# Layer 1 of a four-layer graph network summed transposed before its linear map, with the structure features of layer 2 as message columns

## The chip, the cores and the metric

The kernel runs on one core of one Trainium2 chip: TensorE (matmuls), VectorE, ScalarE, GpSimd, and SyncE, which here only issues DMAs. Each engine has its own instruction queue and works through it strictly in order; semaphores are the only tie between queues. The metric is device time in microseconds, the median of several executions. One further execution was profiled.

## The reference, cut to what matters

16 graphs, each with x (512 x 128) and a weighted adjacency `adj` (512 x 512, symmetric pattern but not symmetric values), go through four layers. Each layer takes `h = max(layernorm(x), 0)` and adds its result to x.

- Layer 0: `relu(D (A + I) D (h W0' + b0))`, with D from the row sums.
- Layer 1: `(D A D + alpha I) h W1' + b1`, D being the inverse square roots of the row sums. The sum over neighbours and the map with W1 are both linear, so either may come first.
- Layer 2: a convolution of 17 taps along the nodes; structure features `s = h w_se' + b_se` (3 numbers per node); a kernel `A2 = exp(-|s_n - s_m|^2)`, called `ker`; messages `msg = relu(h w_msg' + b_msg)`; the neighbour sum `A2 msg`; and a GRU of the convolution, the sum and h.
- Layer 3: attention with 4 heads over the neighbours, softmax masked by `adj > 0`.

## The kernel before, in words

Everything of one graph fits on chip. A graph is four tiles of 128 nodes (`T = 4`, `P = 128`, `N = 512`, `D = 128`). The program is a software pipeline without hardware loops: `turn(g)` is emitted for g from -2 to 19, and in one turn each engine does layers 0 and 1 for graph g+1, layer 2 for graphs g and g-1, and layer 3 for g-1 and g-2. The order of the calls inside each engine's `turn` is written by hand, and it is the order of execution on that engine. The eight PSUM banks are shared by hand too (`A_BANK` and so on): most waits of TensorE that look odd, as `turn_a(j=1)` waiting for `y1_ok`, guard the reuse of a bank.

f32 operands go to TensorE as they are in the layer sums, the transposes and the maps: each such matmul is two passes in the trace (`x2`). Where accuracy allows, operands are split into high and low parts in fp32r and multiplied three times (`split_mm`, lines 995 to 997): the convolution (26 pieces), the GRU, `do_conv1`, `do_s`.

What the change touches:

- Layer 1. TensorE transposes h (`turn_h(1)`), ScalarE copies it out, `linear(1)` maps it with W1, VectorE's `split1` makes `r0 = alpha lin + b1` and `g1 = D lin`, `aggregate(1)` sums over neighbours with 16 matmuls of 128 columns, `take_y1` scales, and `add1` adds the residual that GpSimd (`residual1`) has prepared.
- Structure features. `do_s` makes them as three 32-row groups from a padded weight; `square_s`, `do_sq` and `rest_sq` make minus the squared norm; `sides`, `sides_hi` and `rest_lr` form the two operands `left` and `right`, whose product in `do_dist` is the exponent of `ker`. Each of these works over 512 columns.
- `kernel_adj` multiplies `ker` by the transposed adjacency `aT`: block 0 on VectorE, blocks 1 to 3 on GpSimd. `do_nmp` needs all four, and is the neighbour sum of layer 2.
- GpSimd's `norm(i, q)` makes scale and shift of layer norm i by four small operations, one of them a power (line 516).
- Around these in the queues: `masks` (VectorE builds the attention masks), `do_head` and `do_all` (attention sums), `weigh_e`, `combine`, `total`, `fallback`, `finish` (their combination), `exponents`, `local_max`, `spread_max`.

SyncE's queue has, per turn, the store of an output, the fetch of the graph two ahead once its buffer is free, and the row transfers of the attention.

## Time and profile before

| | |
|---|---|
| median of 3 runs | 834.3 us (833.91 to 834.48) |
| profiled execution | 835.68 us |
| its span | 833.9 us |
| TensorE busy | 93% of the span |
| VectorE / ScalarE / GpSimd busy | 81% / 63% / 54% |
| mean granted clock of TensorE | 0.979 of full speed |

The span runs from the first to the last instruction; the execution's own time has a little more around it. A busy share is the time in which at least one instruction of the engine is under way. On TensorE durations overlap, since one matmul fills the array while another drains; the price of a piece is therefore the distance from its start to the start of what follows it.

### The profile page before, as it was taken

The numbers are of one execution on the slowest core, as the hardware profiler recorded it, in microseconds if no ns is written. First come the engines' busy times: TensorE is split into PE (matmuls) and PEld (weight loads), VectorE is DVE, ScalarE is ACT, GpSimd is POOL, SyncE is SP. The second block draws the span as 40 slices with busy tenths as digits, with TensorE's granted clock in tenths as the row PEclk, the third lists the DMA queues.
The fourth block names the chain that finished last, engine by engine and source line by source line (L and its number), as shares of the span: only waits on it lengthen the run. The fifth ranks groups of instructions, "written<-read, shape, count | busy, mean of one in ns | idle before, by whom it ended". The sixth has DMA issues, their size and how long they took to land. (4 is left out here: it accounts for less than half of the span.)

```text
span 833.9 us, 22329 instructions
## 1 busy us (share of the span) xinstructions
PE 771.4 (93%) x8104; PEld 689.5 (83%) x8104; DVE 677.1 (81%) x1569; ACT 523.4 (63%) x1140; POOL 453.9 (54%) x506
## 2 busy tenths in 40 slices
PE   3679999999999999999999999999999999999734
PEld 2568789899898989899898989899898989877624
DVE  1645769888988989888988989888988989887866
ACT  3364767666766767666766767666766767555321
POOL 2135354666657374656657474666557474645343
PEclk9899999999999999999999999999999999999957
DMA  6220111103021212103021212103021210101010
GB/s 178 64 64 1 64 52 65 53 16 108 8 76 53 77 52 78 52 19 110 4 77 52 77 53 77 53 18 110 3 78 51 79 52 15 52 15 52 15 51 26
DMA packets 39300, 45.90 MB, mean 55 GB/s; under 512 B 4245, under 2 KB 22616, under 8 KB 39064
## 3 DMA queue, kind: packets, MB, share of 16 engines
q1 hardware_dynamic: 39192, 44.48, 17.1%
q8 instruction: 65, 1.06, 0.5%
q14 instruction: 43, 0.35, 0.1%
HBM read 40.15 MB, written 4.33 MB: 53 GB/s over the span
## 5 line engine op out<-in xcount | busy, mean ns | idle before, releaser
L1769 DVE SCALAR_TENSOR_TENSOR S<-nei,hx,adj_on 128x512 bf16<-128x512 f32 x256 | 179.2, 760 | 0.3 <-PE psum L1329 0.3
L1094 PEld LDWEIGHTS psum<-g,aT 128*128 128x128 f32 x1024 | 119.2, 193 | 12.5 <-issue 12.5
L1094 PE MATMUL psum<-g,aT 128*128 128x128 f32 x1024 | 122.3, 278 | 1.5 <-DVE g L1574 1.5
L1329 PEld LDWEIGHTS psum<-gp,S 128*128 128x128 bf16 x3072 | 99.4, 98 | 25.1 <-issue 22.2
L1329 PE MATMUL psum<-gp,S 128*128 128x66 bf16 x3072 | 105.7, 194 | 15.1 <-DVE S L1769 14.3
L995 PE MATMUL psum<-c_hi,w_hi 128*128 128x258 f32 (+2 forms) x320 | 100.3, 313 | 0.6 <-DVE c_lo L1606 0.6
L997 PE MATMUL psum<-c_hi,w_lo 128*128 128x258 f32 (+2 forms) x320 | 95.7, 299 | 0.0
L996 PE MATMUL psum<-c_lo,w_hi 128*128 128x258 f32 (+2 forms) x320 | 95.3, 298 | 0.0
L516 POOL TENSOR_TENSOR ln_rs<-ln_ve,half_pow 128x4 f32<-128x4 f32 x64 | 91.1, 1423 | 0.0
L554 POOL TENSOR_TENSOR ker_kadj<-ker_kadj,aT 128x512 f32<-128x512 f32 x48 | 65.4, 1380 | 6.3 <-ACT ker_kadj L756 6.1
L575 POOL TENSOR_TENSOR gp<-gf,gp 128x1056 bf16<-128x1056 f32 x16 | 35.5, 2220 | 57.9 <-ACT gp L829 57.9
L595 POOL TENSOR_TENSOR fm<-ue,fm 128x512 f32<-128x512 f32 x16 | 19.5, 1218 | 84.4 <-DVE ue L1812 84.3
L996 PEld LDWEIGHTS psum<-c_lo,w_hi 128*128 128x128 f32 x320 | 60.4, 189 | 2.9
L995 PEld LDWEIGHTS psum<-c_hi,w_hi 128*128 128x128 f32 x320 | 60.6, 189 | 2.6 <-issue 0.9
L997 PEld LDWEIGHTS psum<-c_hi,w_lo 128*128 128x128 f32 x320 | 60.3, 188 | 2.0
L511 POOL TENSOR_TENSOR ln_ve<-ln_mv,eps_col 128x4 f32<-128x4 f32 x64 | 29.2, 456 | 58.5 <-DVE ln_mv L1527 48.9
L1185 PE MATMUL psum<-ker_kadj,left_f 128*128 128x512 f32 x128 | 58.6, 601 | 1.6 <-DVE c L1667 1.6
L656 ACT ACTIVATE h<-x,ln_nm,ln_rs 128x128 f32<-128x128 f32 x128 | 52.8, 491 | 8.7 <-POOL ln_nm L519 8.7
L541 POOL TENSOR_TENSOR g<-g,dmask 128x512 f32<-128x512 f32 x16 | 18.4, 1152 | 71.7 <-DVE g L1555 71.7
L842 ACT ACTIVATE sf<-psum 128x264 f32<-128x264 f32 x64 | 24.4, 381 | 51.4 <-PE psum L1329 51.2
L677 ACT ACTIVATE aT<-psum 128x512 f32<-128x512 f32 x64 | 37.6, 590 | 22.3 <-PE psum L1026 22.3
L1296 PE MATMUL psum<-gp,adj_on 128*128 128x132 bf16 x768 | 50.8, 221 | 0.0
(211 smaller groups left out, 2122.6 us busy)
## 6 DMA issues: line engine op xcount, KB each, us to landing
a_nat<-in_adj_dram SPq DMA_DIRECT2D x16, 1024.0 KB, 6.0
nei<-row_dram SPq DMA_DIRECT2D x64, 256.0 KB, 3.7
x_in<-in_x_dram SPq DMA_DIRECT2D x16, 256.0 KB, 6.2
out_dram<-fm SPq DMA_DIRECT2D x16, 256.0 KB, 2.6
ker_kadj<-in_L_gnn_conv_w_dram SPq DMA_DIRECT2D x1, 1088.0 KB
rz<-in_L_gnn_w_ih_dram SPq DMA_DIRECT2D x1, 384.0 KB
row_dram<-eh SPq DMA_DIRECT2D x16, 8.0 KB
gf<-in_L_gnn_w_hh_dram SPq DMA_DIRECT2D x1, 192.0 KB
```

Of the source, the lines that this page charges most:

```text
L516: pool.tensor_tensor(ln_rs[i][:, :], ln_ve[i][:, :], half_pow[:, 0:T], ALU.pow).then_inc(ln_rs_ok[i], 1)
L554: pool.tensor_tensor(kadj[:, j, :], ker[:, j % 2, :], aT[b][:, j, :], ALU.mult).then_inc(kadj_pool, 1)
L656: ins = act.activation(h[i][:, t, :], src[:, t, :], ACT.Relu, bias=ln_nm[i][:, t:t + 1], scale=ln_rs[i][:, t:t + 1])
L677: act.activation(aT[b][:, j, :], bank(A_BANK[j]), ACT.Copy).then_inc(aT_ok, 1)
L995: pe.matmul(dst, wh, mh, start=start, stop=False, skip_group_check=True)
L996: pe.matmul(dst, wh, ml, start=False, stop=False, skip_group_check=True)
L997: return pe.matmul(dst, wl, mh, start=False, stop=stop, skip_group_check=True)
L1094: ins = pe.matmul(bank(at)[:, t * P:(t + 1) * P], aT[b][:, j, t * P:(t + 1) * P], g[:, j, :], start=(j == 0), stop=(j == T - 1), skip_grou ...
L1185: ins = pe.matmul(bank(NMP_BANK), msg[:, j, :], kadj[:, j, :], start=(j == 0), stop=(j == T - 1), skip_group_check=True)
L1296: ins = pe.matmul(dst, adj_on[b][:, j, tn * P:(tn + 1) * P], gp[p][:, j, :, 1, :], start=(j == 0 and p == 0), stop=(j == T - 1 and p == 2) ...
L1329: ins = pe.matmul(dst, S[i % 2][:, j, tn * P:(tn + 1) * P], gp[p][:, j, i, :, :].rearrange("p s c -> p (s c)"), start=(j == 0 and p == 0), ...
L1769: ins = dve.scalar_tensor_tensor(out=S[i % 2][:, j, :], in0=nei[:, i, :], scalar=hx[:, j, D + i:D + i + 1], in1=adj_on[b][:, j, :], op0=AL ...
```

## The change

Layer 1 first sums over neighbours and then maps. `norm(1)` takes D into its scale and shift, so that `g1 = D h` comes directly from ScalarE. `aggregate1` has `g1` as weights and the columns of `aT` as the moving operand, so the sum comes out transposed, as the map needs it. The term alpha I stands in `diag`, the diagonal blocks of `aT` with `alpha * rowsum` added on the diagonal. `linear(1)` maps the result, and `add1` scales by D and adds `x1 + b1`. The structure features become three more columns of the message map; their squares and the split are made with nodes on partitions, and `turn_sides` transposes them. `exp` gets a scale of 2. `mxd` and `ones` span 128 rows. Both `adj` and x are fetched after the small loads at the start, x first. All four orders, the PSUM banks and the waits that follow from them are new.

```diff
 # SyncE
             def fetch(q, b):
+                sp.dma_start(x_in[b][:, :, :], x_v[q]).then_inc(x_loaded[b], 16)
                 sp.dma_start(a_nat[:, :, :], adj_v[q]).then_inc(a_loaded, 16)
-                sp.dma_start(x_in[b][:, :, :], x_v[q]).then_inc(x_loaded[b], 16)
 # GpSimd
+                if i == 1:
+                    rs = ln_rd
+                    pool.wait_ge(dis_ok, q + 1)
+                    pool.tensor_tensor(rs[:, :], ln_rs[i][:, :], dis[:, 1, :], ALU.mult).then_inc(ln_rd_ok, 1)
...
             def residual1(q):
-                pool.tensor_tensor(r0[:, :, :], r0[:, :, :], x1[:, :, :], ALU.add).then_inc(r1_ok, 1)
+                pool.tensor_tensor(x1b[:, :, :], x1[:, :, :], b1B[:, :].unsqueeze(1).broadcast_to([P, T, D]),
+                                   ALU.add).then_inc(x1b_ok, 1)
...
+                if there(g - 3):
+                    fallback(g - 3)
                     finish(g - 3)
...
                 if there(g - 2):
                     weigh_e(g - 2)
+                if there(g + 1):
+                    residual1(g + 1)
                     norm(1, g + 1)
+                if there(g + 2):
+                    norm(0, g + 2)
                 if there(g):
                     kernel_adj(g, 1)
                     kernel_adj(g, 2)
+                if first(g + 2):
+                    norm_powers()
+                if there(g):
                     kernel_adj(g, 3)
                 if there(g - 1):
                     weigh_f(g - 1)
-                if there(g - 2):
-                    fallback(g - 2)
 # ScalarE
+            def take_y1(q):
+                act.activation(y1T, bank(AGG_BANK[1]), ACT.Copy).then_inc(y1_ok, 1)
...
+                act.activation(left[0:K_SIDE, :], bank(SIDE_BANK)[0:K_SIDE, :], ACT.Copy).then_inc(lr_ok, 1)
+                act.activation(right[0:K_SIDE, :], bank(SIDE_BANK)[32:32 + K_SIDE, :], ACT.Copy).then_inc(lr_ok, 1)
...
+                if there(g - 2):
+                    take_head(g - 2, 3)
+                if there(g - 1):
+                    take_ei(g - 1)
+                if there(g):
+                    exps(g, 1)
+                if there(g + 2):
+                    degrees(g + 2)
+                if there(g + 1):
+                    norm(1, g + 1)
+                if there(g):
                     exps(g, 2)
+                    relu_msg(g)
...
 # TensorE
+            def aggregate1(q):
...
+                for j in range(T):
+                    lo, hi, w, last = j * P, (j + 1) * P, g1[:, j, :], j == T - 1
+                    pe.matmul(bank(at)[:, lo:hi], w, diag[:, j, :], start=(j == 0), stop=last, skip_group_check=True)
+                    if lo > 0:
+                        ins = pe.matmul(bank(at)[:, 0:lo], w, aT[b][:, j, 0:lo], start=False, stop=last,
+                                        skip_group_check=True)
+                    if hi < N:
+                        ins = pe.matmul(bank(at)[:, hi:N], w, aT[b][:, j, hi:N], start=False, stop=last,
+                                        skip_group_check=True)
+                ins.then_inc(agg1, 1)
...
+                for t in range(2):
+                    c = slice((2 * i + t) * P, (2 * i + t + 1) * P)
+                    ins = pe.matmul(bank(MSG_BANK[i])[:, t * (D + SE):(t + 1) * (D + SE)], hT2[q % 2][:, c], w_ms[:, :],
+                                    start=True, stop=True, skip_group_check=True)
...
+                for t in range(T):
+                    ins = pe.transpose(bank(SIDE_BANK)[0:48, t * P:(t + 1) * P], sides[:, t, 0:48].bitcast(F32), ident[:, :])
...
                 if there(g - 1):
                     do_nmp(g - 1)
                 if there(g):
-                    aggregate(1, g)
-                if first(g):
-                    turn_weights(2)
-                if there(g - 1):
+                    linear(1, g)
+                if there(g - 1):
+                    do_gru_h(g - 1, 0)
                     do_gru_hn(g - 1)
+                if there(g + 1):
+                    turn_a(g + 1, 1)
+                    turn_h(0, g + 1)
+                if there(g - 2):
+                    do_mean(g - 2)
+                if there(g - 1):
+                    do_gru_n(g - 1, 2)
...
+                if there(g + 1):
+                    aggregate1(g + 1)
 # VectorE
+            def diagonal(q):
+                for t in range(T):
+                    ins = dve.scalar_tensor_tensor(out=diag[:, t, :], in0=ident_alpha[:, :], scalar=degs[:, 1, t:t + 1],
+                                                   in1=aT[b][:, t, t * P:(t + 1) * P], op0=ALU.mult, op1=ALU.add)
...
             def add1(q):
+                for t in range(T):
+                    ins = dve.scalar_tensor_tensor(out=x2[b][:, t, :], in0=bank(LIN_BANK[1])[:, t * P:(t + 1) * P],
+                                                   scalar=dis[:, 1, t:t + 1], in1=x1b[:, t, :], op0=ALU.mult, op1=ALU.add)
...
+                dve.tensor_tensor(s_sq[:, :, :], v5[:, :, 1:V], v5[:, :, 1:V], ALU.mult).then_inc(s_sq_ok, 1)
...
+                dve.tensor_reduce(sq_sum[:, :], s_sq[:, :, :], AX.X, ALU.add).then_inc(sq_sum_ok, 1)
```

TensorE's new order after head 3 of graph g-2 is: `do_ei`, distances 1 and 2, seven convolution pieces, `turn_a(0)`, one piece, `do_guard`, distance 3, twelve pieces, `aggregate1(g+1)`; the next turn begins with `do_nmp(g)`. VectorE's new order ends a turn with `add0`, `adjacent`, `stats(1)`, `local_max`, two variances, `spread_max`, `combine`, `rest_sums`, `exponents`, `kernel_adj(g, 0)`, `weigh_f`, `total`, `conv_h`, `conv_a`, `conv_b`, `degree_sums(g+2)`, `weigh_e`, and begins the next with `isolated`, `masks` 0, `rest`, `split_conv`, `add1`, `split_n`.

## Rows read from the trace of the kernel before

**Rows 1.** The page's first part: busy time, share of the span, instructions of each engine.
```profile
PE 771.4 (93%) x8104; PEld 689.5 (83%) x8104; DVE 677.1 (81%) x1569; ACT 523.4 (63%) x1140; POOL 453.9 (54%) x506
```

**Rows 2.** Table by stretch: start:end, length, busy us of each engine, clock, DMA share.
```profile
core 0: us, PE busy (x) PEld busy (x) DVE busy (x) ACT busy (x) POOL busy (x), PEclk, DMA share, GB/s
0.00:75.55 75.55, 48.98 (x324) 44.49 (x325) 35.10 (x107) 36.64 (x72) 24.09 (x56) 0.95 0.29 85
396.75:443.58 46.83, 46.83 (x507) 42.20 (x505) 41.03 (x97) 32.24 (x72) 28.53 (x31) 1.00 0.19 58
```

**Rows 3.** List by time, TensorE, `do_nmp`: start, duration, instruction, waits.
```profile
75.55 3.60 PE L1185 MATMUL psum<-ker_kadj,left_f 128*128 128x512 f32 x8
...
396.75 3.67 PE L1185 MATMUL psum<-ker_kadj,left_f 128*128 128x512 f32 x8
...
767.90 3.67 PE L1185 MATMUL psum<-ker_kadj,left_f 128*128 128x512 f32 x8 [1.63 <-DVE c L1667]
```

**Rows 4.** List by time, TensorE, one turn: pieces and what starts after them.
```profile
390.42 0.28 PE L995 MATMUL psum<-xs_hi,w_hi 128*128 128x256 f32 x1
...
390.78 0.40 PE L1142 MATMUL psum<-right,left 128*128 128x512 f32 x1
391.02 0.28 PE L995 MATMUL psum<-xs_hi,w_hi 128*128 128x256 f32 x1
...
394.03 0.60 PE L1050 MATMUL psum<-ident,h_light 128*128 128x128 f32 x4
394.47 0.60 PE L1026 MATMUL psum<-ident,a_nat 128*128 128x128 f32 x4
...
400.26 3.73 PE L1094 MATMUL psum<-g,aT 128*128 128x128 f32 x32
403.75 0.47 PE L995 MATMUL psum<-h_hi,w_hi 128*128 128x512 f32 x1
...
418.75 0.47 PE L995 MATMUL psum<-h_hi,w_se_hi 128*128 128x512 f32 x1
...
419.53 1.05 PE L1072 MATMUL psum<-wT,hT 128*128 128x128 f32 x8
...
422.66 0.49 PE L1119 MATMUL psum<-right,neg_sq 64*128 64x512 f32 x1
423.08 3.84 PE L1094 MATMUL psum<-g,aT 128*128 128x128 f32 x32
```

**Rows 5.** List by time, GpSimd, in the same turn.
```profile
384.21 1.11 POOL L602 TENSOR_TENSOR ue<-sf,ee 128x528 f32<-128x528 f32 x1 [1.36 <-ACT sf L842]
...
386.09 0.65 POOL L511 TENSOR_TENSOR ln_ve<-ln_mv,eps_col 128x4 f32<-128x4 f32 x1
...
387.30 2.00 POOL L516 TENSOR_TENSOR ln_rs<-ln_ve,half_pow 128x4 f32<-128x4 f32 x1
389.37 0.20 POOL L519 TENSOR_TENSOR ln_nm<-ln_ng,ln_rs 128x4 f32<-128x4 f32 x1
389.52 2.54 POOL L554 TENSOR_TENSOR ker_kadj<-ker_kadj,aT 128x512 f32<-128x512 f32 x2
...
404.26 1.29 POOL L547 TENSOR_TENSOR r<-r,x 128x512 f32<-128x512 f32 x1
...
422.86 1.01 POOL L516 TENSOR_TENSOR ln_rs<-ln_ve,half_pow 128x4 f32<-128x4 f32 x1
```

**Rows 6.** List by time, VectorE, in the same turn.
```profile
387.20 1.22 DVE L1647 TENSOR_SCALAR adj_on<-aT 128x2048 bf16<-128x2048 f32 x1
...
394.23 0.48 DVE L1659 SCALAR_TENSOR_TENSOR c<-psum,bn_sh,hT 128x256 f32<-128x256 f32 x1 [1.38 <-PE psum L997]
...
402.40 0.65 DVE L1651 TENSOR_TENSOR n_lo<-psum,n_hi 128x512 fp32r<-128x512 f32 x1
```

**Rows 7.** List by time, TensorE, near the start of the program.
```profile
37.08 1.08 PE L1050 MATMUL psum<-ident,h_light 128*128 128x128 f32 x4 [6.22 <-ACT h_light L656]
...
42.48 3.81 PE L1094 MATMUL psum<-g,aT 128*128 128x128 f32 x32 [1.53 <-DVE g L1574]
...
52.61 0.63 PE L1050 MATMUL psum<-ident,h 128*128 128x128 f32 x4 [1.58 <-ACT h L656]
```

More of the change, by code:

```diff
@@ L855, in turn @@
             def turn(g):
+                if there(g):
+                    take_y1(g)
+                if there(g - 2):
+                    first_part(g - 2)
                 if there(g + 1):
-                    degrees(g + 1)
+                    norm(0, g + 1)
                 if there(g - 1):
@@ L1816, in turn @@
             def turn(g):
+                if there(g - 3):
+                    isolated(g - 3)
+                if first(g + 1):
+                    norm_variances()
+                if first(g):
+                    weights_lo(2)
                 if there(g - 2):
+                    masks(g - 2, 0)
                     rest(g - 2)
-                    masks(g - 2, 0)
-                if there(g + 1):
-                    variance(0, g + 1)
-                if there(g - 1):
-                    split_n(g - 1)
-                    conv_b(g - 1)
-                if there(g):
-                    take_y1(g)
-                    add1(g)
                 if there(g - 1):
@@ L1830, in turn @@
                 if there(g):
+                    add1(g)
+                if there(g - 1):
+                    split_n(g - 1)
+                if there(g):
                     stats(2, g)
+                    variance(2, g)
                 if there(g - 3):
                     denominator(g - 3)
-                if there(g):
-                    variance(2, g)
                 if there(g - 2):
@@ L1865, in turn @@
                     divide(g - 3)
-                if first(g + 1):
-                    scale_weights()
-                if there(g + 1):
-                    bias0(g + 1)
                 if there(g - 1):
@@ L1873, in turn @@
                 if there(g):
[L1874 removed]
+                    take_s(g)
                 if there(g - 1):
@@ L1888, in turn @@
                 if there(g):
-                    rest_sums(g)
-                    bias_msg(g)
-                if there(g + 1):
-                    add0(g + 1)
-                    stats(1, g + 1)
-                    variance(1, g + 1)
-                if there(g - 2):
-                    combine(g - 2)
-                    weigh_f(g - 2)
-                if there(g):
-                    kernel_adj(g, 0)
-                    adjacent(g)
+                    sums(g)
                 if there(g + 2):
@@ L1912, in turn @@
                 if there(g):
+                    kernel_adj(g, 0)
+                if there(g - 2):
+                    weigh_f(g - 2)
+                    total(g - 2)
+                if there(g):
                     conv_h(g)
+                    conv_a(g)
+                    conv_b(g)
+                if there(g + 2):
+                    degree_sums(g + 2)
                 if there(g - 1):
                     weigh_e(g - 1)
-                if there(g - 2):
-                    isolated(g - 2)
-                if there(g):
-                    conv_a(g)
-                if first(g + 1):
-                    weights_lo(1)
-                if there(g + 1):
-                    split1(g + 1)
             run(turn)
```

764 lines of the change are left out of this document (367 added, 397 removed).

## The prediction

> **What bounds the kernel now.** I read the busy line of the page first. TensorE is busy 93% of the span, and VectorE, next, 81% [rows 1]. Then I read the table by stretch: from one neighbour sum of layer 2 (`do_nmp`) to the next, in the middle of the program, 46.83 us pass. TensorE is busy in all of it, VectorE 41.03, ScalarE 32.24, GpSimd 28.53, and the granted clock is 1.00, the 2.4 GHz level [rows 2]. The `do_nmp` rows give the frame: 75.55 us before the first, 692.4 us from the first to the last (15 turns), and 66.0 us from there to the end of the span [rows 3]. The list by time then gives each piece its price, taken from its start to the start of what follows, since the durations overlap. Added up so, hardly anything of a middle turn is a TensorE wait. So a turn is as long as TensorE's work, unless another engine's chain becomes longer than the work that now hides it. The profiled execution took 835.68 us for a span of 833.9; the runs shown have a median of 834.3. I sum against 835.68 and take 1.4 off at the end.
>
> **What leaves TensorE, per graph.** `turn_h(1)`: 394.03 to 394.47, 0.44 us. `do_s`: 418.75 to 419.53, 0.78. `do_sq`: 422.66 to 423.08, 0.42. Together 1.64 [rows 4].
>
> **What is added there.** `turn_sides`, four transposes: as the 0.44 of `turn_h`, or a little less for 48 columns of weights; I take 0.40. `do_msg` streams 131 columns for 128 in the same eight passes: 0.80 x 3/128 = 0.02. `linear(1)` only moves behind the sum. `do_guard` contracts 128 partitions for 8, with as many instructions and columns: nothing. Net 1.64 - 0.42 = 1.22 less.
>
> **The transposed sum.** `aggregate1` has 10 matmuls of 128 to 384 columns in place of 16 of 128, with the same 2048 columns. Before, 32 passes of 128 columns take 3.49 us (400.26 to 403.75), 0.109 each, and `do_nmp` takes 3.51 us for 8 passes of 512 columns (396.75 to 400.26), 0.439 each, four times 0.109 [rows 3, 4]. So f32 pays by the column, wide or narrow: 0 gained, within 0.1. The Trainium skill ("TensorE: Matmul & The Clock Gate", Back-to-back issue gap) has a stream of loads and matmuls at about 81 ns for 128 columns and 131 ns for 512. By that rule, an estimate from the page's figures, a column of a wide matmul costs 0.4 of a narrow one's, the sum falls by about 2 us a turn, and the time comes to about 790 us. The row of `do_nmp` speaks against it.
>
> **VectorE.** Gone are the two operations of `split1`, `take_y1`, `rest_sq`, `rest_lr` twice: six of 512 elements. The bias becomes two halves, `add1` four pieces, and `diagonal` four pieces of 128, ten small operations come for the sides. With about 0.65 us for 512 elements, as the `n_lo` row [rows 6], 3.9 go and roughly 3 come: about 1 us less, bounds 0 to 2. With 5.8 us idle per turn [rows 2] that is worth nothing by itself. ScalarE loses six passes over 512 elements and a copy, gains three copies; it was at 32 of 47. Both hide behind TensorE.
>
> **VectorE's chain at the turn's start.** After the convolution's last piece, TensorE waits at `do_gru_n` for `split_n`. Before, `conv_h` starts at 394.23 and `split_n` at 402.40, 8.17 later, ending 8.8 later [rows 6]. The new order puts `conv_b`, `split_conv` and the four pieces of `add1` in front, and takes out `split1` and one variance: about 0.7 more, so 9.5. TensorE in its new order has `aggregate1` 3.5, `do_nmp` 3.5, `linear(1)` 0.9, two GRU products 1.4, two groups of transposes 0.9 and the mean 0.25 in that stretch: 10.45. It holds by nearly 1 us; with pieces of 128 elements at 0.4 us each, by 0.5.
>
> **GpSimd's chain at the turn's end.** This is where I see a new wait. `weigh_e` needs the last head's sums (`take_head` 3). In the new order it is followed by `residual1`, `norm(1)`, `norm(0)` of the graph two ahead, and the three `kernel_adj`, and `do_nmp` waits for the last of these. Queued behind `do_nmp` is all of TensorE; behind `kernel_adj` 3 stands `weigh_f`, for which `first_part` and `rest` wait. Prices [rows 5]: `weigh_e` 1.11. `residual1` 1.29. `norm(1)` 386.09 to 389.52, 3.4 us, of which the power has 2.00; the same power takes 1.01 at 422.86. The added product `ln_rd` is 0.2 as `ln_nm`, or 0.65 as `ln_ve`; with its waits I take 0.5. `norm(0)` then falls where VectorE has little to do: 2.2. Three `kernel_adj` at 1.27: 3.8. Sum 12.3, and 0.8 for the hand-overs from TensorE over ScalarE and back: 13.1. TensorE's own work from the end of head 3 to `do_nmp`: 20 pieces of the convolution at 0.36 (390.42 to 390.78) is 7.2, two distances at 0.24 (390.78 to 391.02) and a third 0.7 in all, two groups of transposes 0.88, guard 0.3, the sum 3.5: 12.6 [rows 4]. The difference, 0.5 us, is my wait per turn. Bounds: with short powers and short small operations the chain is 11 and there is no wait; with every `norm` at 3.4 or above, `ln_rd` at 0.65 and `kernel_adj` at 1.6 it is about 15, a wait of 2.4. I take 0.5, since `norm(1)` meets the same VectorE operations as before (`combine`, a maximum, the spread), while `adjacent` (1.22 us, under the 2.00 us power [rows 5, 6]) now comes ahead of it.
>
> The power's row says that it is held up beside VectorE work: 2.00 against 1.01. The Trainium skill ("SBUF — State Buffer", Who interferes with whom) states that a VectorE instruction in a two-port mode or with two SBUF inputs shuts GpSimd out while it runs, a reduction never. By it `combine` and `kernel_adj` 0 would stretch `norm(1)`, statistics would not. It speaks against this order, which strings more small GpSimd operations together; its price is the upper end above.
>
> **Other waits.** `aggregate1` needs `norm(1)` of ScalarE and the diagonal blocks. GpSimd has it done 0.5 + 1.1 + 1.3 + 3.9, or 6.8 us, after head 3, ScalarE's four pieces add 1.7, and the sum is due at 12.6 - 3.5 = 9.1: 0.6 to spare. `degrees` of the graph two ahead stands in front of `norm(1)` on ScalarE and is done while GpSimd still works. SP's fetch still queues behind the store of an output; x now goes ahead of the adjacency, and what both feed comes half a turn later. The fallback moves a turn later and waits for nothing late. `turn_a(3)` now waits for `bias0`, which can run while TensorE does the two head sums ahead of it. I take nothing for all these, between 0 and 0.3 per turn.
>
> **Start and end.** In the first 75.55 us TensorE is busy 48.98 [rows 2], so these go by chains. The small loads now precede the first adjacency; the first transposes need both, so that gives nothing. The sum of layer 1 for graph 0 starts at 42.48 [rows 7]. A transpose, a copy, a linear map and `split1` in front of it go, 5.4 us from 37.08, but `residual1` (1.3) and parts of the setup that stood behind it (I take 1.1 for their transposes) come ahead of it: 3 earlier. Behind it the copy, the map and the addition come in series, 1.5 back. The transposes of layer 2 (52.61 before [rows 7]) come 1.5 earlier, and another 1.2 of TensorE's work is gone up to `do_nmp`: 2.5 less, bounds -5 and +3. At the end VectorE and the gathers set the time; `do_gru_h` 0 (0.7) and the mean move behind `do_nmp`, the last sum of layer 1 is no longer in front of it, the 1.63 us wait there [rows 3] stays or grows by 0.3. Nothing, bounds -2 and +2.
>
> **The sum.** 835.7 - 15 x 1.22 + 15 x 0.5 - 2.5 = 835.7 - 18.3 + 7.5 - 2.5 = 822.4; less 1.4 gives 821 as a median. I round to 820.5, as the first full turns have fewer gathers and less wait.
>
> **Rivals.**
> 1. GpSimd's chain fits, and TensorE stays without a wait: 834.3 - 18.3 - 2.5 = 813.5. For it: powers of 1.01 us are seen where VectorE is quiet [rows 5]. Against: VectorE is busy 41 of 47 us.
> 2. Slower: GpSimd's chain at its upper end, a wait of 2.4 us before each `do_nmp`, and 0.3 more as `norm(1)` is late for `aggregate1`. 834.3 + 15 x (2.7 - 1.22) - 2.5 = 854. It decides from a chain over 12.6 + 1.22 + 0.17, or 14 us, between head 3 and `do_nmp`. For it: the longest `norm` is 3.4 with all of it held up. Against: that would have to hold for both norms.
> 3. The change doesn't do what it says: the freed 1.22 us come back as small waits spread over the turn (the 0.5 to 1 us margins above, all used up), and the start gains nothing: 834.
> 4. The wide matmuls pay by the instruction: 20 passes for 32 [rows 4] save 3.49 x 12/32 = 1.3 us a turn: 820.5 - 15 x 1.3 = 801. The rule quoted above goes further the same way. Against: the row of `do_nmp`.
>
> **Chances.** Forecast 0.50, its own range 815 to 828; rival 1 0.24; rival 2 0.13; rival 3 0.10; rival 4 0.03. A change of 0.2%, 1.7 us, is about what can be told from none. Rival 3 is split among 0.03 faster, 0.04 same, 0.03 slower, and 0.01 of the forecast goes to same: faster 0.79, same 0.05, slower 0.16. The range 810 to 835 leaves out rival 4, most of rival 2 and a few per cent of the rest.
>
> **What would show it.** Right: no `turn_h(1)`, three fewer L995 to L997 products of `w_se`; the turn between two `do_nmp` at 46.1, 45.6 in rival 1, over 47 in rival 2; a TensorE wait of about 0.5 in front of `do_nmp`, released by GpSimd's `ker_kadj`; `aggregate1` at 3.5 from start to start; the first `do_nmp` near 73. Wrong: a wait elsewhere, at `do_gru_n` for `n_lo` or at `aggregate1` for `h`; an `aggregate1` of 2 us or less; a first `do_nmp` later than 75.5.

## The result, and the profile after

The changed kernel takes 825.98 us (median of 4 runs, 825.64 to 826.71) against 834.11 us for the kernel before (833.91 to 834.48) on the same chip: a ratio of 0.9903, 95% interval 0.9886 to 0.992. The profiled execution has a span of 824.2 us, 9.7 less than before.

The page's first part and the table by stretch of the changed kernel answer to [rows 1, 2]. The columns are the same; the last stretch starts at the last `do_nmp`.

```profile
PE 755.4 (92%) x7848; PEld 668.8 (81%) x7848; DVE 657.4 (80%) x1735; ACT 474.0 (58%) x1076; POOL 421.6 (51%) x519
```

```profile
0.00:79.43 79.43, 52.84 (x314) 46.64 (x315) 35.10 (x120) 34.99 (x72) 27.88 (x60) 0.91 0.27 81
79.43:755.20 675.77, 664.20 (x6996) 590.25 (x6994) 572.67 (x1538) 421.74 (x966) 368.93 (x440) 1.00 0.17 56
391.89:437.78 45.89, 45.42 (x490) 40.54 (x489) 39.94 (x109) 29.18 (x67) 25.92 (x32) 1.00 0.19 59
755.20:824.20 69.00, 38.34 (x541) 31.88 (x541) 49.59 (x79) 17.24 (x38) 24.80 (x19) 0.78 0.08 28
```

The 9.7 us come apart with [rows 3]. From the first `do_nmp` to the last, 675.8 us pass instead of 692.4, 16.6 less. In front of the first there are 3.9 more, behind the last 3.0 more. About 1.4 of the 3.9 is work that the new order put in front of the first `do_nmp`: `aggregate1` of graph 1 (3.49) came ahead of it, `linear(1)` (0.89) and `do_gru_h` 0 (0.77) went behind it, and one `turn_h(1)` (0.43) is gone. About 1.0 of the 3.0 is work that went behind the last one (`do_gru_h` 0 and the mean). So a middle turn says more: ten of them, from 208.55 to 666.85, are 45.83 us each. Before, ten took 46.84 each. **The turn fell by 1.0 us.** And it is no longer all TensorE: busy 45.42 of 45.89, where it was busy in all 46.83 [rows 2].

The missing 0.47 stands in TensorE's list by time for the middle turn of the changed kernel (start, duration, instruction; in brackets the idle time ahead and what ended it):

```profile
391.89 3.60 PE L1193 MATMUL psum<-ker_kadj,left_f 128*128 128x512 f32 x8
...
398.03 0.60 PE L1034 MATMUL psum<-ident,h_light 128*128 128x128 f32 x4
398.96 0.46 PE L1262 MATMUL psum<-wx,hsB 128*128 128x128 f32 x2 [0.33 <-DVE x L1575]
399.56 0.47 PE L980 MATMUL psum<-n_hi,w_hi 128*128 128x512 f32 x1
...
404.51 1.05 PE L1052 MATMUL psum<-wT,hT_light 128*128 128x128 f32 x8
...
416.08 3.78 PE L1066 MATMUL psum<-g,aT 128*128 128x128 f32 x32
...
434.29 0.38 PE L1083 MATMUL psum<-diag,g 128*128 128x128 f32 x2
...
437.78 3.60 PE L1193 MATMUL psum<-ker_kadj,left_f 128*128 128x512 f32 x8
```

`do_mean` (L1262) waits 0.33 us for `add1` on VectorE, since the mean shares a PSUM bank with `linear(1)`; over the middle of the program 4.0 us in 13 such waits. Behind it `do_gru_n` (L980) starts 0.14 us after the mean's end, for `n_lo`. Then nothing waits up to the next `do_nmp`. Three marks cut the turn for what follows: `do_nmp` to `aggregate0` 24.19 us, `aggregate0` to `aggregate1` 18.21, `aggregate1` to `do_nmp` 3.49.

GpSimd's chain in the same turn, by time:

```profile
426.02 1.11 POOL L607 TENSOR_TENSOR ue<-sf,ee 128x528 f32<-128x528 f32 x1 [2.35 <-ACT sf L832]
427.09 1.29 POOL L551 TENSOR_TENSOR x1b<-x,b1B 128x512 f32<-128x512 f32 x1
428.35 1.08 POOL L509 TENSOR_TENSOR ln_ve<-ln_mv,eps_col 128x4 f32<-128x4 f32 x1
...
429.54 1.01 POOL L514 TENSOR_TENSOR ln_rs<-ln_ve,half_pow 128x4 f32<-128x4 f32 x1
...
431.47 0.66 POOL L523 TENSOR_TENSOR ln_nm<-ln_ng,ln_rd 128x4 f32<-128x4 f32 x1
...
433.62 3.77 POOL L559 TENSOR_TENSOR ker_kadj<-ker_kadj,aT 128x512 f32<-128x512 f32 x3
437.33 1.06 POOL L572 TENSOR_TENSOR gf<-hx,ee 128x512 f32<-128x512 f32 x1
```

From `weigh_e` to the end of the third `kernel_adj` it is 426.02 to 437.39, 11.4 us; `do_nmp` starts at 437.78 and waits for nothing. The power that took 2.00 us in `norm(1)` before [rows 5] takes 1.01. ScalarE turns `norm(1)`'s result into `g` from 432.16 to 433.81, and `aggregate1` starts at 434.29.

And VectorE, from the end of one turn into the next:

```profile
390.63 0.88 DVE L1524 TENSOR_SCALAR degs<-rowsum 128x4 f32<-128x4 f32 x1
391.43 1.08 DVE L1525 SCALAR_TENSOR_TENSOR degs<-rowsum 128x4 f32<-128x4 f32 x1
392.44 0.68 DVE L1761 TENSOR_TENSOR gf<-hx,ee 128x512 f32<-128x512 f32 x1
...
393.28 2.73 DVE L1782 SCALAR_TENSOR_TENSOR S<-nei,hx,adj_on 128x512 bf16<-128x512 f32 x4
395.93 1.25 DVE L1771 TENSOR_TENSOR gf<-gf,gp 128x1056 f32<-128x1056 f32 x1
397.10 0.68 DVE L1688 SCALAR_TENSOR_TENSOR c_lo<-c,c_hi 128x512 fp32r<-128x512 f32 x1
397.70 1.11 DVE L1575 SCALAR_TENSOR_TENSOR x<-psum,dis,x1b 128x128 f32<-128x128 f32 x4
398.74 0.68 DVE L1664 TENSOR_TENSOR n_lo<-psum,n_hi 128x512 fp32r<-128x512 f32 x1
```

`n_lo` is ready at 399.4, 10.8 us after `conv_h` (388.59). The masks, which stood behind `split1` and `rest` before, are now ahead of it all, and `degree_sums`, two operations on 4 columns, lasts 1.9 us.

### The profile page after: what moved, and what is told of

It is laid out like the page before. It is cut to its first block and busy times, and to the rows that moved or that the text cites. A ratio compares the mean times of both kernels' runs of the same rounds, so it can differ in the third digit from the quotient of the medians.

```text
span 824.2 us, 21940 instructions
## 1 busy us (share of the span) xinstructions
PE 755.4 (92%) x7848; PEld 668.8 (81%) x7848; DVE 657.4 (80%) x1735; ACT 474.0 (58%) x1076; POOL 421.6 (51%) x519
## 2 busy tenths in 40 slices
DMA packets 39426, 45.89 MB, mean 56 GB/s; under 512 B 4371, under 2 KB 22742, under 8 KB 39190
## 5 line engine op out<-in xcount | busy, mean ns | idle before, releaser
L1782 DVE SCALAR_TENSOR_TENSOR S<-nei,hx,adj_on 128x512 bf16<-128x512 f32 x256 | 182.3, 773 | 13.1 <-PE psum L1339 13.1
L1339 PE MATMUL psum<-gp,S 128*128 128x66 bf16 x3072 | 104.0, 195 | 10.9 <-POOL gp L580 10.4
L980 PE MATMUL psum<-c_hi,w_hi 128*128 128x258 f32 (+2 forms) x320 | 101.3, 316 | 0.7 <-DVE c_lo L1590 0.7
L514 POOL TENSOR_TENSOR ln_rs<-ln_ve,half_pow 128x4 f32<-128x4 f32 x64 | 66.7, 1042 | 0.0
L980 PEld LDWEIGHTS psum<-c_hi,w_hi 128*128 128x128 f32 x320 | 61.0, 191 | 3.7 <-issue 0.8
L559 POOL TENSOR_TENSOR ker_kadj<-ker_kadj,aT 128x512 f32<-128x512 f32 x48 | 60.8, 1295 | 4.1 <-ACT ker_kadj L746 4.1
L1066 PE MATMUL psum<-g,aT 128*128 128x128 f32 x512 | 61.7, 280 | 0.0
L1066 PEld LDWEIGHTS psum<-g,aT 128*128 128x128 f32 x512 | 60.0, 196 | 0.3
L1304 PEld LDWEIGHTS psum<-gp,adj_on 128*128 128x128 bf16 x768 | 46.8, 96 | 6.4 <-issue 6.2
L1193 PEld LDWEIGHTS psum<-ker_kadj,left_f 128*128 128x128 f32 x128 | 24.4, 194 | 30.5 <-issue 29.7
L660 ACT ACTIVATE g<-x,ln_nm,ln_rd 128x128 f32<-128x128 f32 x64 | 26.4, 484 | 39.3 <-POOL ln_nm L523 39.3
```

What stands on the lines that cost most here:

```text
L514: pool.tensor_tensor(ln_rs[i][:, :], ln_ve[i][:, :], half_pow[:, 0:T], ALU.pow).then_inc(ln_rs_ok[i], 1)
L559: pool.tensor_tensor(kadj[:, j, :], ker[:, j % 2, :], aT[b][:, j, :], ALU.mult).then_inc(kadj_pool, 1)
L660: ins = act.activation(h[i][:, t, :], src[:, t, :], ACT.Relu, bias=ln_nm[i][:, t:t + 1], scale=rs[:, t:t + 1])
L980: pe.matmul(dst, wh, mh, start=start, stop=False, skip_group_check=True)
L1066: ins = pe.matmul(bank(at)[:, t * P:(t + 1) * P], aT[b][:, j, t * P:(t + 1) * P], g0[:, j, :], start=(j == 0), stop=(j == T - 1), skip_gro ...
L1193: ins = pe.matmul(bank(NMP_BANK), msg[:, j, :], kadj[:, j, :], start=(j == 0), stop=(j == T - 1), skip_group_check=True)
```

## Experiments

Two theories stood at first. **TensorE theory**: the turn is TensorE's own work, plus a hold at its start that VectorE's chain causes. **Chain theory**: a chain over GpSimd sets the turn's end and takes any further gain. Every run is compared with the kernel before on its own chip, and times are quoted as a ratio where they must be compared with the changed kernel's 0.9903. "Turn" is the mean of ten middle turns, read from the `do_nmp` rows.

**1. `split_conv` behind `split_n`.**

```
                 if there(g - 1):
-                    split_conv(g - 1)
                 if there(g):
                     add1(g)
                 if there(g - 1):
                     split_n(g - 1)
+                    split_conv(g - 1)
```

> The changed kernel, with split_conv(g-1) behind add1(g) and split_n(g-1) on VectorE instead of ahead of them. In the changed kernel VectorE reaches add1 and split_n at 397.70 and 398.74, and TensorE's do_mean waits 0.33 us for add1 (4.0 us in 13 turns), the next product 0.24 us more than the work ahead of it takes for n_lo. Theory A (VectorE's chain from conv_h to split_n holds TensorE at the start of each turn): x and n_lo come 0.6 us earlier, both holds go, a middle turn is 45.3 to 45.5 instead of 45.83, and the time falls by 5 to 8 us to 818 to 821. Rival B (the wait is a symptom, something else late in the turn, such as GpSimd's chain before do_nmp, takes the time back): less than 2 us, 824 to 826.

Measured: 828.73 us, ratio 0.9928 (0.991 to 0.9947); turn 46.20, 0.37 longer. Both theories missed it. VectorE, GpSimd and TensorE of this kernel, three excerpts by time:

```profile
396.25 0.67 DVE L1664 TENSOR_TENSOR n_lo<-psum,n_hi 128x512 fp32r<-128x512 f32 x1
396.85 2.39 DVE L1688 SCALAR_TENSOR_TENSOR c_lo<-c,c_hi 128x512 fp32r<-128x512 f32 x1
```

```profile
396.48 2.21 POOL L580 TENSOR_TENSOR gp<-gf,gp 128x1056 bf16<-128x1056 f32 x1 [5.87 <-ACT gp L819]
```

```profile
399.30 0.50 PE L980 MATMUL psum<-c_hi,w_hi 128*128 128x512 f32 x1 [0.59 <-DVE c_lo L1688]
```

`x` and `n_lo` do come early enough and the old holds go. But `c_lo`, 0.68 us in the changed kernel, now starts while GpSimd's `third_part` runs and takes 2.39: it ends 0.5 after `third_part` does (396.48 to 398.69). `do_gru_c` waits for it, 7.7 us in 13 waits. What was freed is paid back with interest two GRU products later.

**2. Three convolution pieces left out**, of those between `aggregate0` and `do_nmp`.

```
-                    do_conv2(g, range(0, 6))
+                    do_conv2(g, (0, 1, 5))
```

> The changed kernel with three of the 25 convolution pieces left out (pieces 2, 3 and 4 of the odd taps, which lie between aggregate0 and do_nmp): nine products of 256 columns, 1.07 us of TensorE's work a turn. Theory A (TensorE alone sets the turn, GpSimd's chain before do_nmp has at least 1 us to spare): -1.07 a turn, 16 us less, 810. Theory B (GpSimd's chain from the scaled y0 to the last kernel_adj ends some 0.4 us before do_nmp starts): only 0.4 a turn, 6 to 8 us less, 818 to 820, and do_nmp waits 0.6 to 0.7 for GpSimd. Theory C (my forecast's sum, in which GpSimd already sets the start of do_nmp): no gain, 826, and a wait of over 1 us.

Measured: 822.05 us, ratio 0.9847; turn 45.89. **1.07 us of TensorE's work left the turn and the turn did not shorten.** (The first `do_nmp` of the profiled execution is at 76.54, not 79.43, which accounts for 2.9 us; more on that below.) The stretch from `aggregate0` to `aggregate1` is 18.20 us, as before. TensorE at the end of a turn of this kernel:

```profile
431.09 0.46 PE L1083 MATMUL psum<-diag,g 128*128 128x128 f32 x2 [0.79 <-ACT g L660]
```

So `aggregate1` waits for `g`, 10.3 us in 13 waits. ScalarE ends `g` at 430.83, 17.94 us after `aggregate0` starts (412.89); in the changed kernel 17.73 (433.81 - 416.08), with `aggregate1` due at 18.21. With 0.26 from `g`'s end to the first product (431.09 - 430.83), the changed kernel has 0.2 us to spare there. Chain theory holds, but at another place than expected: at `aggregate1`, over `norm(1)`, and not at `do_nmp`.

**3. `do_conv1`'s products twice.**

```
+                split_mm(bank(CONV1_BANK), w_hi[:, 0, :], w_lo[:, 0, :], h2_hi[:, :], h2_lo[:, :], True, True)
                 split_mm(bank(CONV1_BANK), w_hi[:, 0, :], w_lo[:, 0, :], h2_hi[:, :], h2_lo[:, :], True, True
```

> The changed kernel with do_conv1's three products of 512 columns issued twice, which puts back the kind of work that do_s was. If what the turn gained is TensorE's removed work, three such products are worth 0.70 us a turn and the time rises by 10.5 to 11.5 us to 837. If the turn is set elsewhere (VectorE's or GpSimd's chain), TensorE absorbs part of it and the rise is below 6 us.

Measured: 832.52 us, ratio 0.9975 (0.9959 to 0.999), 0.7% above the changed kernel's; turn 46.60, 0.77 longer, for three products of 0.23 from start to start. Work added ahead of `aggregate0` is paid in full in the turn: the stretch from `do_nmp` to it grows by 0.77, the two others stay. The time rose by less than the 10.5 to 11.5 us expected, some 6 us by the ratios: in the profiled execution the first `do_nmp` comes 3.4 us earlier than in the changed kernel's, and the last turn is 2.1 shorter. That work removed there would be worth its rows is not shown by this run, and experiment 5 speaks against it.

**4. One more `residual1` on GpSimd.**

```
-                pool.tensor_tensor(x1b[:, :, :], x1[:, :, :], b1B[:, :].unsqueeze(1).broadcast_to([P, T, D]), ALU.add).then_inc(x1b_ok, 1)
+                for done in (once_ok, x1b_ok):
+                    pool.tensor_tensor(x1b[:, :, :], x1[:, :, :], b1B[:, :].unsqueeze(1).broadcast_to([P, T, D]), ALU.add).then_inc(done, 1)
+                    pool.wait_ge(once_ok, q + 1)
```

> The changed kernel with residual1's sum on GpSimd done twice, 1.29 us more in the chain that ends before do_nmp. The chain now seems to end 0.4 us before TensorE is ready (last kernel_adj 437.39, do_nmp 437.78). Theory B (margin 0.4): a wait of 0.9 to 1.0 before do_nmp, 13 to 15 us slower, 839 to 841. Theory A (margin of over 1 us): under 4 us slower. Theory C (GpSimd sets it already): the full 1.29 a turn, 19 us slower, 845.

Measured: 839.67 us, ratio 1.0056 (1.0039 to 1.0073); turn 46.79, 0.96 longer for 1.29 to 2.1 more in the chain. The size is that of theory B; the place is again `aggregate1`, which waits for `g` (10.3 us in 13 waits), with no wait for GpSimd at `do_nmp`.

**5. `masks(g-2,0)` behind `variance(2,g)`.**

```
-                    masks(g - 2, 0)
                     rest(g - 2)
...
+                    masks(g - 2, 0)
                     masks(g - 2, 1)
```

> The changed kernel with masks(g-2,0), 2.73 us on VectorE, moved from ahead of rest, split_conv, add1 and split_n to behind variance(2,g), next to masks(g-2,1); its consumer do_head(g-2,0) starts only at 405.40 in the middle turn. Theory A (TensorE's order is held at the turn's start only by VectorE's x and n_lo): add1 then runs when linear(1) is done (396.2 to 397.3) and n_lo is ready near 398.0, so both holds (0.33 and 0.24) go, and c_lo is not late as it was with split_conv behind split_n. The stretch from do_nmp to aggregate0 falls from 24.2 to 23.65, the stretch from aggregate0 to aggregate1 stays 18.2; turn 45.3, time 7 to 8 us below the changed kernel, 818 to 819. Rival B (what is freed is handed to the next wait, as in the run with split_conv moved): 45.8 or more, no gain.

Measured: 832.45 us, ratio 0.9974 (0.9961 to 0.9987); turn 45.92. Rival B. From `do_nmp` to `linear(0)` it is 11.67 us instead of 12.62, so 0.95 is won; at `aggregate0` it is gone again (24.14 for 24.19):

```profile
411.82 0.66 PE L1236 MATMUL psum<-ident,zd 128*128 128x128 f32 x4 [0.24 <-DVE zd L1719]
```

`turn_x3` waits for `blend`, 3.6 us in 12 waits, `do_conv1` takes 0.26 longer and the head sum between it and `aggregate0` 0.2 longer than in the changed kernel. The later masks push `mix` and what follows. Read so, VectorE is the limit of the whole stretch, not of one spot. The end is slower too: from the last `do_nmp` (757.12) to the end of the span 73.6 us for 69.0, and the turn before it 44.86 for 42.99. That this is because nothing stands between the masks and the head sums there is argued; no run takes it apart.

**6. The pieces out, and the chain to `g` shortened.**

```
                 if there(g + 1):
                     residual1(g + 1)
+                if there(g - 2):
+                    weigh_e(g - 2)
+                if there(g + 1):
                     norm(1, g + 1)
...
+                if there(g + 1):
+                    variance(1, g + 1)
                 if there(g - 1):
                     local_max(g - 1)
```

> The kernel with three convolution pieces left out (pieces 2, 3 and 4 of the odd taps), and in it the chain to g shortened: on GpSimd residual1 ahead of weigh_e (norm(1) no longer stands behind both), on VectorE variance(1) ahead of local_max. Leaving the pieces out alone gave a turn of 45.93, no shorter than the changed kernel's 45.83, with a wait of 0.79 for g before aggregate1. Theory D (the chain aggregate0, self0, scale_y0, add0, stats, variance, norm(1) on GpSimd, h(1) on ScalarE, aggregate1 is 17.9 us long and sets the stretch of 18.2): norm(1) starts up to 1.2 us earlier, the wait goes, the turn falls to 44.9 to 45.1 and the time to 808 to 811. Rival A (TensorE's removed pieces were not worth what the rows say, or another wait stands behind g): turn stays above 45.6, time above 819.

Measured: 809.61 us, ratio 0.9699 (0.9682 to 0.9716), 12.4 us below experiment 2 on the same work; turn 44.80. Theory D, in place, and in size to 0.1 us of the turn. ScalarE of this kernel, where `aggregate0` starts at 408.15 and `aggregate1` at 425.29, 17.14 later and without a wait:

```profile
423.16 1.65 ACT L661 ACTIVATE g<-x,ln_nm,ln_rd 128x128 f32<-128x128 f32 x4 [1.15 <-POOL ln_nm L523]
```

`g` is done 16.66 us after `aggregate0`, 1.1 earlier than in the changed kernel, and the three pieces are now worth their 1.07. This is the undoing that settles the chain: the same pieces gain nothing with one order of four small steps, and all of their time with another.

**7. Both reorderings, nothing left out.** The edits of 5 and 6 together.

> The changed kernel with both reorderings: masks(g-2,0) behind variance(2,g) on VectorE, and the chain to g shortened (residual1 ahead of weigh_e on GpSimd, variance(1) ahead of local_max on VectorE). Nothing is left out. In the changed kernel g is ready some 0.2 us before TensorE needs it, so a shorter chain by itself wins nothing: the same as with the masks alone, turn 45.3, 818 to 819. If it is faster than the masks alone by over 1.5 us, TensorE was held by g or GpSimd's kernel_adj in places that the middle turn does not show. Slower than that: residual1 beside adjacent on VectorE costs what norm(1) gains.

Measured: 830.44 us, ratio 0.9952 (0.9939 to 0.9964); nine of the ten turns 45.65 to 45.68, one 47.01, so a mean of 45.80, not 45.3. 0.16 a turn is won, and the end is as slow as in 5 (73.5 us). `g` is now done 16.40 us after `aggregate0`, 1.34 earlier than in the changed kernel, and `aggregate1` still starts 18.24 after it: with the pieces in, `g` is not what TensorE waits for, as the 0.2 us to spare said.

**8. `aggregate1` in pieces of 128 columns.**

```
-                    pe.matmul(bank(at)[:, lo:hi], w, diag[:, j, :], start=(j == 0), stop=last, skip_group_check=True)
-                    if lo > 0:
-                        ins = pe.matmul(bank(at)[:, 0:lo], w, aT[b][:, j, 0:lo], start=False, stop=last,
-                                        skip_group_check=True)
...
+                    for t in [j] + [t for t in range(T) if t != j]:
+                        src = diag[:, j, :] if t == j else aT[b][:, j, t * P:(t + 1) * P]
+                        ins = pe.matmul(bank(at)[:, t * P:(t + 1) * P], w, src, start=(j == 0 and t == 0), stop=last,
+                                        skip_group_check=True)
```

> The changed kernel with aggregate1 issued as 16 products of 128 columns instead of ten of 128 to 384, the same columns in all. If a float32 product pays by the column (aggregate1 3.49 us in both kernels), nothing moves: 3.49, 825 to 827. If each instruction has a price of its own (of the order of 0.1 us, as my fourth rival had it), aggregate1 takes 0.5 to 0.7 more and the time rises by 8 to 10 us.

Measured: 824.25 us (820.59 to 826.79), ratio 0.9875 (0.985 to 0.9899); turn 45.87. The sum takes 3.57 us (384.84 to 388.41) for 3.49: 0.08 for six more products. Wide products save next to nothing.

**9. `degree_sums` a turn later, behind the masks.**

```
                     masks(g - 2, 0)
+                if there(g + 1):
+                    degree_sums(g + 1)
+                if there(g - 2):
                     rest(g - 2)
...
-                if there(g + 2):
-                    degree_sums(g + 2)
```

> The changed kernel with degree_sums (two operations on 128x4) taken from behind conv_b, where they last 0.88 and 1.08 us beside GpSimd's last kernel_adj and weigh_f, and put one turn later, behind masks(g-2,0), where GpSimd idles. Theory E (a small VectorE operation whose operands are all in SBUF ends only when GpSimd's running operation ends; beside an idle GpSimd it takes 0.15 to 0.2, as in the start at 15.95 us): they take 0.3 together; weigh_e starts 1.7 us earlier, but is now itself the one that runs beside GpSimd's weigh_f and lasts 1.6 instead of 0.68, so x and n_lo come 0.4 to 0.7 us earlier, the stretch from do_nmp to aggregate0 loses 0.4 to 0.55 of its 24.2 us, the turn is 45.3 to 45.45 and the time 819 to 822. Rival B (as with the masks moved, the freed time comes back at turn_x3, do_conv1 or aggregate0 because VectorE is the limit of the whole stretch): turn over 45.7, no gain; but here VectorE's own work falls by 1.5 us, so the stretch should shorten. Rival F (the durations are the operations' own): no change at all.

Measured: 825.31 us (820.54 to 826.6), ratio 0.9879 (0.9858 to 0.99); turn 45.81. VectorE:

```profile
390.85 1.41 DVE L1761 TENSOR_TENSOR gf<-hx,ee 128x512 f32<-128x512 f32 x1
392.18 1.10 DVE L1764 COPY gf<-ee 128x16 f32<-128x16 f32 x2
393.19 0.16 DVE L1810 TENSOR_SCALAR flag<-bf 128x16 f32<-128x16 f32 x1
393.27 2.73 DVE L1782 SCALAR_TENSOR_TENSOR S<-nei,hx,adj_on 128x512 bf16<-128x512 f32 x4
395.92 0.16 DVE L1524 TENSOR_SCALAR degs<-rowsum 128x4 f32<-128x4 f32 x1
395.99 0.15 DVE L1525 SCALAR_TENSOR_TENSOR degs<-rowsum 128x4 f32<-128x4 f32 x1
```

Theory E has the mechanism: 0.16 and 0.15 us with GpSimd idle, for 0.88 and 1.08. But the gain is handed on at once. `gf` starts 1.8 us earlier after `conv_h`, now beside GpSimd's last `kernel_adj` (to 391.71), and takes 1.41 for 0.68; its copies stand beside GpSimd's `weigh_f` (391.66 to 393.16) and end with it, 1.10 for 0.25. `add1` comes 0.08 earlier in its turn (5.73 us after `do_nmp` for 5.81), and `n_lo` no more than that, where 0.4 to 0.7 was expected.

**10. Three reorderings**: `degree_sums` as in 9, the chain to `g` as in 6, and half of the masks.

```
-                    masks(g - 2, 0)
+                    masks(g - 2, 0, range(2) if there(g) else range(T))
...
                     split_n(g - 1)
+                if there(g - 2) and there(g):
+                    masks(g - 2, 0, range(2, T))
```

> Three reorderings of the changed kernel, nothing left out: degree_sums one turn later behind the masks; only two of the four operations of masks(g-2,0) ahead of rest, split_conv, add1 and split_n, the other two behind split_n (all four ahead in the last turns, where no add1 stands behind them); the chain to g shortened (residual1 ahead of weigh_e, variance(1) ahead of local_max). If VectorE sets the stretch from do_nmp to aggregate0 and g sets the next to within 0.2 us, the first falls to 23.6 and the second stays at TensorE's own 18.2: turn 45.3, 818 to 820, below both kernels. If the freed time comes back in the middle (mix_z, h_lo, g0), the turn stays at 45.7 and the time at 824 to 827.

Measured: 822.95 us (818.77 to 825.24), ratio 0.9853 (0.9831 to 0.9876); turn 45.65. No hold at the start of the turn any more: `linear(0)` 11.68 us after `do_nmp`, 0.94 less; `aggregate0` 23.90 after it, 0.29 less; from there to `aggregate1` 18.23, TensorE's own work. Two thirds of what the start wins come back before `aggregate0`. The turn is that of the expectation's second case, the time a little below it.

**11. `turn_weights(1)` behind `aggregate0(0)`**, in the first turns only: the call moved three lines down.

> The changed kernel with the ten transposes of turn_weights(1) in the first turns behind aggregate0(0) instead of ahead of it; the rest is untouched. aggregate0(0) starts 1.6 us earlier than at 29.23, x1 and g of graph 0 follow. If the start is a chain of dependent steps, the first do_nmp comes 1 to 1.6 us earlier and the time falls by as much, 824.5 to 825. If the start is set by which parts of it run at half clock, the first do_nmp lands anywhere between 75.5 and 79.5, as in the runs so far of kernels whose starts are alike, and the median moves by less than 1 us or not at all.

Measured: 822.91 us (821.57 to 824.46), ratio 0.9854 (0.9833 to 0.9874); turn 45.90, as it should be. First `do_nmp` at 76.19. The ratio is 0.5% below the changed kernel's, more than the 1 to 1.6 us that were expected of the chain, and it does not come from the chain: `aggregate0(0)` starts at 27.77 for 29.23, but takes 4.85 us for 3.74, and the sum of layer 1 for graph 0 starts at 42.56, 0.8 later than in the changed kernel. What is earlier comes behind it, where the granted clock is 1.00 from 45 to 75 us, for 0.84 and 0.91.

**12. 10 and 11 together.**

> The three reorderings of the run before last (degree_sums behind the masks, half of masks(g-2,0) behind split_n, the chain to g shortened; turn 45.61, 822.95) together with turn_weights(1) behind aggregate0(0) (822.91 by itself, turn 45.90). If the two gains have separate places, the turns and the start, they add: 825.98 less 3 and less 2 to 3, so 819 to 821, the fastest of all kernels that leave nothing out. If both medians were only the luck of the start's clock, the sum is no faster than either, 822 to 824.

Measured: 823.28 us (821.62 to 824.4) against 835.6 for the kernel before on that chip: ratio 0.9845 (0.9823 to 0.9868), turn 45.65. Not faster than either part within the intervals, so the two gains do not add up to what 10 and 11 suggested. It is the lowest ratio of the kernels that leave nothing out. Its interval lies just below that of the changed kernel (0.9886 to 0.992), and so do those of 10 and 11; among the three none is shown to be best. Part of the distance is the start's spread: experiment 8, whose turn is no shorter than the changed kernel's, is at 0.9875, and its interval overlaps all of these. What is shown for 10 and 12 is the turn, 45.65 for 45.83.

**The start.** In the profiled executions of the changed kernel and of experiment 1 TensorE has the same instructions up to the first `do_nmp`. They start within 0.3 us of each other up to 42 us, 1.5 us apart at 47 and 3.9 us at `do_nmp`. First the changed kernel, then experiment 1 (table by stretch; TensorE busy, clock, DMA share):

```profile
45.00:60.00 15.00, 10.39 (x59) 0.84 0.27 88
60.00:75.00 15.00, 15.00 (x116) 0.91 0.01 2
```

```profile
45.00:60.00 15.00, 10.16 (x73) 1.00 0.27 88
60.00:75.00 15.00, 15.00 (x119) 1.00 0.00 1
```

and their second `aggregate0`:

```profile
59.94 5.06 PE L1066 MATMUL psum<-g,aT 128*128 128x128 f32 x32
```

```profile
57.38 3.73 PE L1066 MATMUL psum<-g,aT 128*128 128x128 f32 x32
```

With the clock partly at the 1.2 GHz level the same sum takes 5.06 us instead of 3.73. TensorE had waited for steps of the chain just ahead of it, but it had done so in both executions, and by the same amounts:

```profile
55.40 0.65 PE L1034 MATMUL psum<-ident,h 128*128 128x128 f32 x4 [1.92 <-ACT h L660]
```

```profile
53.88 0.63 PE L1034 MATMUL psum<-ident,h 128*128 128x128 f32 x4 [1.92 <-ACT h L660]
```

So these waits alone do not settle the level. What goes with it is the time of the first `do_nmp`: the mean granted clock up to there is 0.91 in the changed kernel (79.43), 0.95 to 0.96 in experiments 1, 3 and 11 (75.53, 76.04, 76.19), 0.98 in experiment 10 (72.85) and 0.89 in experiment 4 (81.18); experiment 2, which leaves work out, has 0.91 and 76.54. Of the ten kernels with this start or nearly so (the changed one and experiments 1 to 9), the first `do_nmp` of the profiled execution was at 75.5 to 76.5 in four and at 78.3 to 81.2 in six; experiment 10 had it at 72.85 and experiment 12, whose start differs by a few transposes, at 78.20. Single runs of experiments 8 and 9 lie between 820.5 and 826.8, a spread of the same kind.

## Why the prediction came out as it did

The forecast was 820.5 us, with 815 to 828 as its range; 825.98 lies inside. The larger part of that is luck: the turn has nearly the wait that was forecast, but at another place and from another engine, and the start and the end went the other way.

**TensorE's work sets the turn: right.** The turn fell with TensorE's work, and put back (experiment 3) it is paid in full. The forecast had 46.1 for the turn; it is 45.83.

**The net work removed, 1.22: too small.** TensorE is busy 45.42 us in the middle turn, 1.4 less. `turn_sides` is 0.44 (420.06 to 420.50) where I took 0.40, and `do_msg` 0.87 (411.07 to 411.57 and 413.48 to 413.85) instead of 0.80 plus 0.02, so the added side was if anything low. The rest is the order. The first fp32r product after an operation of another type lasts 0.48 where its neighbours last 0.39, and a middle turn has 9 such changes where it had 13. I counted work and no changes of type. That this explains the 0.2 to 0.3 is argued from the rows; no run isolates it.

**The transposed sum, 0: right.** 3.49 us before and after; experiment 8 adds 0.08 for six more products. That refutes rival 4. The Trainium skill's 81 and 131 ns ("TensorE: Matmul & The Clock Gate", Back-to-back issue gap), which would have given 790, do not hold for these f32 passes, 0.109 and 0.439 us each.

**A wait of 0.5 for GpSimd before `do_nmp`: wrong in place and size.** There is none in any run. The chain on GpSimd was put at 12.3 us, with hand-overs 13.1; it is 11.4 (426.02 to 437.39), and 12.0 from the end of head 3 (425.35). TensorE's own work from there to `do_nmp` is 12.4, near the 12.6 of the forecast. The term that was mis-sized most is `norm(0)`, 1.54 for 2.2. `norm(1)` with its added product is 3.7 for 3.9, as good as forecast, but made up otherwise: the power is 1.01 for 2.00, and three small steps, `ln_ve`, `ln_rd` and `ln_nm`, took 1.08, 0.76 and 0.66 for 0.20 each, beside VectorE's `combine`, `weigh_f` and `total`. So the rule of the Trainium skill that I weighed ("SBUF — State Buffer", Who interferes with whom) did bite at `combine`, but not at the power.

**"The sum has 0.6 to spare" for `norm(1)`: too large, and underrated as a limit.** It has 0.2 to spare (experiment 2). Experiments 2, 4 and 6 show that this chain, not the one to `do_nmp`, is what stands next behind TensorE between `aggregate0` and `aggregate1`. I had left it out of the rivals except for 0.3 us in the second.

**VectorE's chain at the turn's start, "holds by 1, or by 0.5": wrong, by 1.3.** I had 9.5 us from `conv_h` to the end of `split_n`; it is 10.8. Left out was that the order puts `degree_sums` beside GpSimd's `kernel_adj` and `weigh_f`, 1.9 us for 0.3, and at `do_mean` I had not priced the wait for the shared bank at all. This is the wait that the forecast's 0.5 turned into: 0.33 and 0.14. For the turn the forecast was thus near for a wrong reason: 0.5 of waiting, at the other end and from another engine.

**Start, -2.5: wrong.** +3.9 in the profiled execution, 1.4 of it work put ahead, which stands in no term of the forecast. Experiments 1 and 3, whose starts have nearly the clock of the start before (0.95 and 0.96; 0.95 in [rows 2]), have the first `do_nmp` at 75.5 and 76.0 for 75.55. So the chain gained only what paid for the 1.4 more work, not 2.5 on top of it, and the clock then adds up to 4. One step that failed is the sentence on the small loads, that putting them ahead of the first adjacency "gives nothing". The first transposes of `adj`, before and after:

```profile
11.20 2.82 PE L1026 MATMUL psum<-ident,a_nat 128*128 128x128 f32 x12 [0.65 <-DVE mask_sb L1443]
```

```profile
13.04 1.94 PE L1009 MATMUL psum<-ident,a_nat 128*128 128x128 f32 x8 [3.34 <-DMA a_nat<-in_adj_dram]
```

They now wait for the adjacency itself and start 1.8 us later; ScalarE's row sums, which need it too, start at 12.93 for 6.01. All runs with the new start have these transposes at 13.0 to 13.9, and none has the old order of the loads, so what this costs at `do_nmp` is not isolated. Behind it, `turn_weights(1)`, 1.6 us, and the wait of 1.57 for the scaled weights ahead of it (24.85) stand in front of `aggregate0(0)`, which starts at 29.23; I had 1.1 for the setup. The sum of layer 1 for graph 0 then starts at 41.74 for 42.48, 0.7 earlier where I had 3.

**End, 0: wrong by 3.** 69.0 for 66.0, outside the bounds of -2 and +2; 1.0 of it is moved work. The other 2.0 lie in the stages behind the last `do_nmp`; no run took them apart, and the cause stays open.

**Sum.** Forecast for the profiled span: -18.3 + 7.5 - 2.5 = -13.3. Measured: -16.6 + 3.9 + 3.0 = -9.7. Of the 16.6, 2.4 is moved work, so the 15 turns gave 14.2 for the 10.8 of the forecast; the start and the end lost 4.5 without that work, where a gain of 2.5 was forecast. The two errors partly cancel. Rival 1, no wait for GpSimd, was right on its condition, but its time needed the start's gain and a turn without VectorE's hold.

## What to carry to other kernels

When one engine is busy all the time, list the chains that end just ahead of it with their margins, each at the instruction that waits, since the next limit is the one with the least margin: leaving out 1.07 us of the bottleneck's work gained nothing until four small steps elsewhere were reordered. A freed wait is only a gain if the engine that caused it is also relieved up to the next meeting point; moving its work behind that point hands the wait on. In a start that goes by chains, the clock differed between executions with the same instructions and much the same waits, and moved the first `do_nmp` by up to 4 us, so judge it by several executions and not by one.

## What the runs showed of the hardware

- A VectorE operation whose operands all lie in SBUF, started while GpSimd adds or multiplies and is not itself held up, ends only after it: `degree_sums` 0.88 and 1.08 us beside `kernel_adj` and `weigh_f`, 0.16 and 0.15 beside an idle GpSimd (experiment 9); `c_lo` 2.39 for 0.68 (experiment 1). `n_lo` of the same size, with one operand in PSUM, takes 0.68 at 398.74 while GpSimd's `third_part` runs from 398.37 to 400.57. The Trainium skill ("SBUF — State Buffer", Who interferes with whom) has the exclusive lock and the two-input rule, and these rows agree; that an operation on four columns pays as much as a large one, the rows show.
- Beside a GpSimd power it is not so. `rest_c1` on VectorE, 128x512 with both operands in SBUF, starts inside a power in 14 turns of the changed kernel and takes 0.69 in each. So for a power the rows differ from the lock for the whole instruction that the Trainium skill states in the same place. VectorE and then GpSimd in the middle turn:

```profile
416.23 0.69 DVE L1590 TENSOR_TENSOR c_lo<-c,c_hi 128x512 fp32r<-128x512 f32 x1 [0.22 <-ACT c_hi L714]
```

```profile
416.13 1.02 POOL L514 TENSOR_TENSOR ln_rs<-ln_ve,half_pow 128x4 f32<-128x4 f32 x1
```

- VectorE holds up GpSimd too: `ln_ve` on GpSimd 1.08 us at 428.35, beside `combine`, and 0.20 elsewhere.
- An f32 product's price goes with its columns down to 128: six more instructions for the same columns cost 0.08 us in all.
- The first fp32r product of 512 columns after an f32 or a bf16 operation lasts 0.48 us instead of 0.39.
